# Layer 0 attention: four PSUM banks for scores and two for row scores, and one exponential for two heads

### What is the reference?

```python
x = x + _L0_attn_ref(_layernorm(x), ...)   # the change acts here
x = x + _L0_ffn_ref(_layernorm(x), ...)    # 64 experts, top 6
x = x + _L1_attn_ref(_layernorm(x), ...)   # latent attention, causal
x = x + _L1_ffn_ref(_layernorm(x), ...)

# inside _L0_attn_ref, after q and k are rotated and normalised
logits = jnp.einsum('bhqd,bhkd->bhqk', qn, kn) / jnp.sqrt(jnp.float32(HD))
att = jax.nn.softmax(logits, axis=-1)
a = jnp.einsum('bhqk,bhkd->bhqd', att, v)
a = a.transpose(0, 2, 1, 3).reshape(b, c, d)
return a @ Wo + bo
```

### Which lines change?

`s_ps` gets four banks and `m_ps` two; the total stays at six of eight. A score block goes into bank u mod 4, a row score block into bank u mod 2, and the waits on the earlier readers follow. One ScalarE operation takes the exponential of two neighbouring banks (two heads, 1024 elements per partition), after both are written. TensorE's order of matmuls stays as it was.

```diff
-    BANK = [u % 3 for u in range(NU - 1)] + [1]
-    BACK = [next(n for n in range(1, NU) if BANK[(u - n) % NU] == BANK[u]) for u in range(NU)]
+    BANKS_S, BANKS_M = 4, 2
...
-        s_ps = l.ps("s_ps", [P, 3, 512])
-        m_ps = l.ps("m_ps", [P, 3, 512])
+        s_ps = l.ps("s_ps", [P, BANKS_S, 512])
+        m_ps = l.ps("m_ps", [P, BANKS_M, 512])
...
-                    if not (isinstance(g, int) and g == 0 and u < BACK[u]):
-                        pe.wait_ge(max_done, g * NU + (u - BACK[u] + 1))
-                    pe.matmul(m_ps[:, BANK[u], :], q_g[0:QK0, g, j, qt * P:(qt + 1) * P],
+                    if not (isinstance(g, int) and g == 0 and u < BANKS_M):
+                        pe.wait_ge(max_done, g * NU + (u - BANKS_M + 1))
+                    pe.matmul(m_ps[:, u % BANKS_M, :], q_g[0:QK0, g, j, qt * P:(qt + 1) * P],
...
-                    pe.wait_ge(w_done, g * NU + (FREE_S + u - BACK[u] + 1))
-                    pe.matmul(s_ps[:, BANK[u], :], k_g[0:ROWS0, g, j, kt * P:(kt + 1) * P],
+                    if u % 2 == 0:
+                        pe.wait_ge(w_done, g * NU + (FREE_S + u - BANKS_S + 2))
+                    pe.matmul(s_ps[:, u % BANKS_S, :], k_g[0:ROWS0, g, j, kt * P:(kt + 1) * P],
...
-                def weight(g, s, j):
-                    act.wait_ge(s_done, g * NU + (4 * s + j + 1))
+                def weights(g, s, j):
+                    act.wait_ge(s_done, g * NU + (4 * s + j + 2))
...
-                    act.activation(w[:, s % 2 * 4 + j, :], s_ps[:, BANK[4 * s + j], :], ACT.Exp, scale=HD ** -0.5
-                                   ).then_inc(w_done, 1)
+                    act.activation(w[:, s % 2 * 4 + j:s % 2 * 4 + j + 2, :], s_ps[:, j:j + 2, :], ACT.Exp, scale=HD ** -0.5
+                                   ).then_inc(w_done, 2)
...
-                    for j in range(4):
-                        weight(g, s, j)
+                    for j in (0, 2):
+                        weights(g, s, j)
```

More of the change, by code:

```diff
@@ L744, in maximum @@
                     dve.wait_ge(m_done, g * NU + (u + 1))
-                    dve.tensor_reduce(half_max[:, u:u + 1], m_ps[:, BANK[u], :], AX.X, ALU.max).then_inc(max_done, 1)
+                    dve.tensor_reduce(half_max[:, u:u + 1], m_ps[:, u % BANKS_M, :], AX.X, ALU.max).then_inc(max_done, 1)
                 def parts(g):
```

### What does the profiler show before the change?

The page is one execution under the profiler, slowest core; times in us unless marked ns, Lnnn a source line. Parts: engine busy times, 40 slices in busy tenths (PEclk is TensorE's granted clock), DMA queues, the critical chain, the costliest instruction groups (busy, mean ns, idle before and its releaser), DMA issues. The chain is left out here.

```text
span 2522.3 us, 38297 instructions
## 1 busy us (share of the span) xinstructions
PE 2094.2 (83%) x10740; PEld 1349.3 (53%) x10740; DVE 1320.5 (52%) x2824; ACT 1118.2 (44%) x2286; POOL 705.6 (28%) x820
## 2 busy tenths in 40 slices
PE   5887999999850247999984789999979999997698
PEld 2543233322430124888874347777755577775587
DVE  5776988885044013444433665666535545552433
ACT  1664477777310001222221347777614577773222
POOL 1331000000103730001002517777800366662100
PEclk7786799999655558999997899999989899998899
DMA  7900000000104311678762201111100010102000
GB/s 214 284 1 1 1 1 0 0 1 1 38 1 138 111 52 54 208 223 260 223 209 89 67 13 39 42 51 42 53 11 0 6 32 21 32 23 76 1 17 17
DMA packets 185258, 167.43 MB, mean 66 GB/s; under 512 B 19939, under 2 KB 170837, under 8 KB 184918
## 3 DMA queue, kind: packets, MB, share of 16 engines
q1 hardware_dynamic: 173078, 136.93, 18.4%
q0 software_dynamic: 10720, 29.44, 3.5%
q10 hardware_dynamic: 1376, 0.02, 0.0%
HBM read 96.15 MB, written 61.60 MB: 63 GB/s over the span
## 5 line engine op out<-in xcount | busy, mean ns | idle before, releaser
L2456 POOL TENSOR_TENSOR w_rest<-work,w_head 128x512 fp32r<-128x512 f32 (+3 forms) x384 | 394.3, 1040 | 229.8 <-ACT w_head L2413 193.7
L745 DVE TENSOR_REDUCE half_max<-m_ps 128x1 f32<-128x512 f32 x512 | 316.8, 683 | 54.4 <-PE m_ps L670 53.9
L2302 DVE TENSOR_REDUCE piece_max<-m_ps 128x1 f32<-128x512 f32 (+3 forms) x384 | 202.5, 550 | 217.2 <-PE m_ps L2227 171.2
L799 ACT ACTIVATE weights<-s_ps 128x512 f32<-128x512 f32 x512 | 266.4, 604 | 100.0 <-PE s_ps L685 100.0
L2413 ACT ACTIVATE w_head<-work 128x512 fp32r<-128x512 f32 (+3 forms) x384 | 201.4, 525 | 110.7 <-PE o_ps L2263 103.4
L670 PE MATMUL m_ps<-kT,qT 96*128 (+1 forms) x512 | 212.3, 418 | 7.6 <-PEq L374 3.6
L2409 ACT ACTIVATE work<-s_ps 128x512 f32<-128x512 f32 (+3 forms) x384 | 187.4, 488 | 53.2 <-PE s_ps L2251 28.4
L685 PE MATMUL s_ps<-qT,kT 99*128 (+1 forms) x512 | 191.3, 386 | 7.3 <-ACT weights L799 7.3
L1000 PE MATMUL ex_up_ps<-rowsT,ex_wgv 128*128 128x256 f32 (+1 forms) x768 | 178.5, 382 | 3.6 <-DMA ex_wo<-in_L_ffn_wo_dram 2.2
L2263 PE MATMUL o_ps<-w_head,lat_head 128*128 128x512 f32 (+3 forms) x384 | 172.9, 450 | 1.2 <-POOL w_rest L2456 1.2
L1000 PEld LDWEIGHTS ex_up_ps<-rowsT,ex_wgv 128*128 128x128 f32 (+1 forms) x768 | 143.6, 187 | 27.7 <-issue 2.0
(11 more groups left out here) (369 smaller groups left out, 4197.9 us busy)
## 6 DMA issues: line engine op xcount, KB each, us to landing
slots<-zero SPq DMA_DIRECT2D x8, 3456.0 KB, 27.5
rows<-slots SPq DMA_DIRECT2D x64, 256.0 KB, 2.8
slots<-ex_out SPq DMA_DIRECT2D x64, 256.0 KB, 2.1
ex_wgv<-in_L_ffn_wg_dram SPq DMA_DIRECT2D x72, 176.0 KB, 2.7
ex_wgv<-in_L_ffn_wv_dram SPq DMA_DIRECT2D x72, 176.0 KB, 3.0
ex_wo<-in_L_ffn_wo_dram SPq DMA_DIRECT2D x72, 128.0 KB, 2.9
oT<-work SPq DMA_DIRECT2D x64, 128.0 KB
w_down<-l_inverse SPq DMA_DIRECT2D x32, 256.0 KB
```

What stands on the lines that cost most here:

```text
L745: dve.tensor_reduce(half_max[:, u:u + 1], m_ps[:, BANK[u], :], AX.X, ALU.max).then_inc(max_done, 1)
L799: act.activation(w[:, s % 2 * 4 + j, :], s_ps[:, BANK[4 * s + j], :], ACT.Exp, scale=HD ** -0.5).then_inc(w_done, 1)
L2302: dve.tensor_reduce(piece_max[:, qt, k0 // 512:k0 // 512 + 1], m_ps[:, r % 2, 0:n], AX.X, ALU.max).then_inc(d["max_done"], 1)
L2456: pool.tensor_tensor(w_rest[:, s % 3, c0:512], w[:, s % 3, c0:512], w_head[:, s % 3, c0:512], ALU.subtract).then_inc(d["w_rest_done"], 1)
```

### How long did it take before?

| | |
|---|---|
| runs | 2528.66, 2516.51, 2524.07 us |
| profiled execution | 2523.93 us, span 2522.3 us |
| TensorE | 2094.2 us busy (83%) |
| VectorE | 1320.5 us (52%) |
| ScalarE | 1118.2 us (44%) |
| L745 reduction of `m_ps`, 512 times | 316.8 us, 683 ns each |
| L799 exponential of `s_ps`, 512 times | 266.4 us, 604 ns each |
| L670 row scores, 512 times | 212.3 us, 418 ns each |
| L685 scores, 512 times | 191.3 us, 386 ns each |
| L697 products with v, 1024 times | 136.2 us, 604 ns each |

### Faster or slower?

The kernel now needs 1.9% more time.

The changed kernel takes 2569.26 us (median of 10 runs, 2564.67 to 2577.86) against 2523.43 us (2515.80 to 2535.19) for the kernel before on the same chips: 45.8 us more, ratio 1.0188 with a 95% interval of 1.0165 to 1.0211. The profiled executions have spans of 2566.8 and 2522.3 us.

A forecast was written before the change was run, and what follows sets the result against it. The prediction took TensorE to bound the kernel in mid-stage, with the wait for a row-score bank moving onto its path. It summed 2524 + 52 + 7 - 5 to about 2578 us and forecast 2577 us, between 2555 and 2595.

The forecast's parts named there:

- the fourth row score: Mid-stage step: with two row-score banks it starts at 1.99 instead of 1.54 us, delaying everything behind by 0.45 us.
- The prediction's rival: Mid-stage: VectorE's spare 0.36 us per step swallows the wait, giving 2517 us; chances 0.03 faster, 0.04 within half a per cent.
- The third row score: Mid-stage step: with two row-score banks it can start at 1.39 instead of 1.10 us after the step's first score.
- The term for the steps: Mid-stage steps with row scores: 109 steps lose about 0.48 us each waiting for a row-score bank, 52 us.
- The front: The 76 row scores ahead of the first step, at half clock: about 0.09 us more each, 7 us.
- The tail: Last group: four score banks remove the fourth score's wait for ScalarE, 0.3 us in 16 steps, 5 us less.
- Fewer exponential operations: Mid-stage: fewer and longer exponentials are off the path, since ScalarE has slack; no term in the sum.

### Why was the prediction right?

**The main cause is the third row-score bank.** The prediction said that with two banks TensorE would have to wait in every step for VectorE to reduce an earlier block. A step is a key tile for four heads: four scores and four row scores in turn, then a product with v. Taking that bank away alone in the kernel before, with scores and exponentials untouched, gave 2575.55 us against 2527.74 on the same chip, a ratio of 1.0189; the full change has 1.0188. The 106 steps with row scores that can be compared took 318.63 us before, 359.58 with the change and 359.54 with that one edit. When each reduction read only half of its columns, these steps took 312.11 us with three banks and 320.18 with two: the difference of 41 us shrank to 8.

**Not a shortage on VectorE.** The four reductions of a step take 2.54 us of a step that grew from 2.85 to 3.31 us, so VectorE has more spare time than before. What counts is the round of one bank: matmul, reduction, release. With two banks the fourth row score must wait for the second reduction, which starts 1.25 us into the step and releases its bank some 0.74 us later, at 1.99. TensorE would have been there at 1.54. The prediction put the fourth row score at 1.99 and the loss at 0.45 to 0.57 us per step; the trace has 1.99 and 0.46. The prediction's rival, that VectorE's spare time would swallow the wait, fell with that; its price of 2517 us was also added up wrongly, as 2524 - 5 is 2519.

**The third row score came at the forecast time only outside the loop.** The prediction had it at 1.39 us, with a bank coming back 0.74 us after its reduction starts. In a mid-stage step it started at 1.48, 0.83 us after. The kernel runs 96 of the 106 steps in a loop (`Fori`) and the last ten written out behind it. In all 96 the weight load of the third row score starts 0.82 to 0.83 us after the step's first reduction, and in the ten it starts 0.74 to 0.75 us after, as in this one (timeline of the changed kernel, start us, length us):

```profile
623.61 0.39 PE L685 MATMUL s_ps<-qT,kT 99*128 99x512 bf16 x1
...
624.26 2.49 DVE L745 TENSOR_REDUCE half_max<-m_ps 128x1 f32<-128x512 f32 x4 [0.82 <-PE m_ps L669]
...
625.00 0.10 PEld L669 LDWEIGHTS m_ps<-kT,qT 96*128 96x128 bf16 x1 [0.63 <-DVE half_max L745]
625.01 0.39 PE L669 MATMUL m_ps<-kT,qT 96*128 96x512 bf16 x1
...
625.61 0.39 PE L669 MATMUL m_ps<-kT,qT 96*128 96x512 bf16 x1
```

The wait for the fourth row score ends later than either, so a plain step is 3.31 us long in both places. When each reduction in the changed kernel read only half of its columns, the same delay did count: the bank came back at 1.21 us in the loop and at 1.12 behind it, and the steps took 2.97 and 2.88 us. That kernel took 2528.93 us instead of the 2505 expected. What in the loop costs the 0.08 us stays open.

**The term for the steps was a quarter too large.** The prediction had 109 steps x 0.48 = 52 us; the trace has 40.95 over 106 steps, 0.386 each. It took the plain step of 2.85 us for all of them. In fact a group of 16 steps took 48.22 us before and 54.34 after, which is 3.01 and 3.40 per step, as two steps in a group carry the transposes of the output, and in several VectorE has normalisation and the parts of the maximum to do besides. There three banks make TensorE wait too, as in this step of the kernel before (timeline):

```profile
311.80 0.38 PE L685 MATMUL s_ps<-qT,kT 99*128 x1
312.48 0.39 PE L670 MATMUL m_ps<-kT,qT 96*128 x1 [0.29 <-DVE half_max L745]
312.80 1.06 PE L697 MATMUL o_ps<-weights,v_now 128*32 128x512 f32 x8
```

Over plain steps of 2.85 the 16 lose 48.22 - 16 x 2.85 = 2.6 us before, and over plain steps of 3.31 they lose 54.34 - 16 x 3.31 = 1.4 us after. So the longer step hides 1.2 us per group, some 8 us in all, of what the engines' other work cost already. Most of that is VectorE's: with halved reductions and three banks the 16 steps took 47.19 us, 1.0 less than with whole ones.

**The front: 7 us forecast, 10.2 measured.** The row scores that run alone behaved as said: 0.70 us per block instead of 0.60, and the first score's weights are loaded at 281.2 us instead of 273.3 (0.6 us of that arose before the row scores began). The forecast stopped there, and that is its miss: from this load to the second product it takes another 12.1 us instead of 9.8. With the row-score bank taken away alone it took 10.1, and 10.1 as well with two row-score banks, four score banks and single exponentials. So 2.0 of the 2.3 us come with the paired exponential. It starts only when two scores are written, and in this trace ScalarE's load of the exponential's table had come to stand behind that wait:

```profile
283.09 1.28 ACT L799 ACT_TABLE_LOAD   x1 [7.12 <-PE s_ps L685]
284.38 1.94 ACT L799 ACTIVATE weights<-s_ps 128x1024 f32<-128x1024 f32 x2
285.46 0.61 PE L685 MATMUL s_ps<-qT,kT 99*128 99x512 bf16 x1 [0.32 <-ACT weights L799]
```

In the kernel before this load ran at 268.48 us, under the row scores, and the first exponential began at 274.27. The granted clock has a part in it too: it is 1.00 from 280 us on in the kernel before, and still 0.50 between 285 and 290 us in the changed one. These are its two levels, 2.4 and 1.2 GHz. A matmul of 512 columns then follows the one before it after 0.22 us at the first and 0.43 at the second. The Trainium skill ("TensorE: Matmul & The Clock Gate", section "Wait — 56ns, not 53.3ns?") has 215.7 and 426.7 ns for the same two cases, and the trace agrees. How the 2.0 us divide between the table load, the wait for two scores and the clock was not taken apart.

**The tail: 5 us gain forecast, 5.5 measured.** In the 18 steps without row scores TensorE no longer waits for ScalarE before the fourth score; they take 39.58 instead of 45.07 us, 0.3 us less each. The size per step was the forecast one, over 18 steps instead of 16. This gain is that of the fourth score bank: with three score banks and two row-score banks the same steps took 45.06 us. With single exponentials on four banks they took 37.17 us, so pairing gives 2.4 us of it back.

**Fewer exponential operations were worth nothing.** The prediction left them out of the sum, since ScalarE has slack in every step with row scores. Going back to one exponential per head left the time at 2569.70 us, with 13.9 us more work on ScalarE. That holds for the steps with row scores. At the two ends, where TensorE does wait for ScalarE, the pairs cost 2.0 and 2.4 us in the trace, and the prediction had no term for that.

The sum, 2524 + 52 + 7 - 5 = 2578, erred by 11 us in the steps and by 3 us the other way in front; measured are 2569.26 us, a ratio of 1.0188 (1.0165 to 1.0211). So the mechanism was right, and the total came closer than its largest term, since the two errors have opposite signs.

### What carries over to other kernels?

Count PSUM banks by their round, not by the load on the engine that empties them: write, wait for the reader to start, read, release. An engine that is busy for 2.5 of 2.85 us can still stop the writer if its blocks come in a burst and the buffer holds two; put the round of the n-th block against the time at which the in-order engine comes to the block that needs its bank. And before merging operations of an engine, look whether anything ever waits for that engine, and where: 14 us less work on ScalarE bought no time here and cost some 4 us at the ends of the stage, while the row-score bank that was given up for it cost 48 when taken away alone.

### What did the runs show of the hardware?

- **An exponential of 1024 elements** per partition out of PSUM takes 1023 ns, one of 512 takes 604: 0.82 ns per element and 185 ns fixed. Back to back the single ones start every 0.49 us ((2.06 - 0.604) / 3), so pairs save only 266.4 - 259.9 = 6.5 us of 266, since some 0.12 us of the fixed part of each was overlapped already. By "VectorE: DVE Perf Modes" in the Trainium skill (section "The TRN2 errata — SBUF-src ops pay a fixed extra latency per instruction") such an operation takes 172 cycles plus one per element at 1.2 GHz, 997 and 570 ns by estimate; the traces are 3 and 6% above.
- **A reduction of 256 columns** takes 425 ns, one of 512 takes 683.
- **A bank's return after its reduction starts**: 0.74 us with reductions of 0.68 us, so TensorE's next weight load starts some 0.06 us after the reduction's end. In the steps inside the loop the first wait of a step ends at 0.83 us, 0.14 us after that end; in the ten steps written out behind the loop it is 0.74 us there as well. With halved reductions of 0.42 us the two are 0.56 and 0.48 us.
- **The table load of the exponential** takes 1.28 us. It ran at 268.48 us, under the row scores, in the kernel before, and at 283.09 us, with TensorE soon waiting, in the changed one.
- **The granted clock** rose to 1.00 at some 280 us in the kernel before, 6 us after the first score. With two row-score banks and single exponentials it rose 6 us after the first score too (at 287 to 288 us), and in the changed kernel 10 us after it, at 291 us. TensorE had stood still there for 0.32 us before its score at 285.46, until the first paired exponential was done. In the kernel before with halved reductions the granted clock was 1.00 at 235 us already; why isn't shown.
